# FP4 feed-forward stage: the gated add of y and x's scaling back move from VectorE to ScalarE and GpSimd, and the rstd steps move between two passes

### What does this kernel compute?

```python
def fp4_quant_dequant(x):
    xb = x.reshape(shape[:-1] + (shape[-1] // BLOCK, BLOCK))
    scale = jnp.max(jnp.abs(xb), axis=-1, keepdims=True) / 6.0
    scale = jnp.maximum(scale, jnp.float32(1e-12))
    xn = xb / scale
    idx = jnp.searchsorted(_MID, jnp.abs(xn))
    q = _GRID[idx] * jnp.sign(xn) * scale
    return q.reshape(shape)

def fp4_linear(x, w):
    return jnp.einsum('bsk,nk->bsn', fp4_quant_dequant(x), fp4_quant_dequant(w))
...
h = silu(fp4_linear(x, w_gate)) * fp4_linear(x, w_up)      # 704 columns
y = fp4_linear(h, w_down)                                   # 256 columns
```

### What does the change do?

ScalarE copies y of tile i - 2 out of PSUM, scaled by the gate, into one of two new buffers (y_copy); GpSimd adds the copy to the rows. VectorE does so for the last tile alone, as before. In the turns that round both x and h, VectorE's last step (scale_back) covers h's 704 columns alone, and GpSimd scales x's 256 columns back; in turns of x alone GpSimd does it too. VectorE's next block_scale waits for GpSimd's scaling (s_qx), since it overwrites the scales. TensorE's transposes of x wait for s_qx, and its products with the down weights wait for the copy of y (s_yc) instead of the add. The 13 rstd steps and the shift no longer stand in turn -1: they are spread over turns 1 and 2, seven each, between the steps of the pass.

```diff
--- before.py
+++ after.py
@@ -2512,7 +2512,7 @@
         "x_normed", "h", "scaled", "rounded", "row_shift", "zero_rows"))
     s_t, s_xqT, s_gu, s_silu, s_ht, s_hT = (sem(n) for n in (
         "x_turned", "xT", "gate_up", "silu", "h_turned", "hT"))
-    s_y, s_x, s_dve = (sem(n) for n in ("y", "x", "dve"))
+    s_y, s_x, s_dve, s_yc, s_qx = (sem(n) for n in ("y", "x", "dve", "y_copied", "x_rounded"))
     gate = g.gates[:, 7:8]
     rows_of = g.packed
     pairs = (NT - 6) // 2
@@ -2523,6 +2523,8 @@
     xqT = sb("xqT", [128, KC, ROWS], F32)
     silu = sb("silu", [ROWS, N3], F32)
     hT = sb("hT3", [128, HC, ROWS], F32)
+    y_copy = [sb(f"y_copy{i}", [ROWS, D], F32) for i in range(2)]
+    first_of = lambda t: Rounding(raw[:, 0:D], rounded[t][:, 0:D], *room)
 
     products = ps[:, 1:4, :].rearrange("p b n -> p (b n)")
     gate_up = (products[:, 0:N3], products[:, N3:2 * N3])
@@ -2540,7 +2542,7 @@
             def body(turn):
                 if tiled(turn.i - 2):
                     t = turn.i - 2
-                    held(sp, g, s_x, t + 1)
+                    held(sp, g, s_x, t + 2)
                     sp.dma_start(out_rows[bass.ds(t * ROWS, ROWS), :], rows_of.x[:, t, :]).then_inc(g.s_out, 16)
             skewed(Steps(sp, s_dve), 0, 2, NT + 1, pairs, body, start=3)
             held(sp, g, g.s_out, 16 * NT)
@@ -2566,6 +2568,10 @@
                     act.activation(hT[:, 0:4, :], ps[:, 5, 0:4 * ROWS].rearrange("p (c s) -> p c s", c=4), ACT.Copy)
                     act.activation(hT[:, 4:6, :], ps[:, 6, 0:2 * ROWS].rearrange("p (c s) -> p c s", c=2),
                                    ACT.Copy).then_inc(s_hT, 1)
+                if tiled(i - 2) and not (isinstance(i, int) and i == NT + 1):
+                    act.wait_ge(s_y, i - 1)
+                    at_least(act, s_x, i - 2)
+                    act.activation(y_copy[par][:, :], y(par), ACT.Identity, scale=gate).then_inc(s_yc, 1)
                 if tiled(i + 3):
                     normed_row(i + 3)
                 if tiled(i + 1):
@@ -2575,15 +2581,46 @@
                     act.activation(silu[:, :], gate_up[0], ACT.Silu).then_inc(s_silu, 1)
             skewed(Steps(act, s_dve), 0, -2, NT, pairs, body, start=3)
 
+        @block.gpsimd
+        def _(pool):
+            def body(turn):
+                i, par = turn.i, turn.u
+                if tiled(i - 2) and not (isinstance(i, int) and i == NT + 1):
+                    pool.wait_ge(s_yc, i - 1)
+                    if tiled(i):
+                        pool.wait_ge(s_hm, i + 1)
+                    pool.tensor_tensor(rows_of.x[:, i - 2, :], rows_of.x[:, i - 2, :], y_copy[par][:, :],
+                                       ALU.add).then_inc(s_x, 1)
+                if tiled(i + 2):
+                    t = first_of(par)
+
+                    pool.wait_ge(s_q, i + 3)
+                    at_least(pool, s_t, i + 1)
+                    pool.tensor_tensor(t.dst, t.scaled, t.wide(t.scale), ALU.mult).then_inc(s_qx, 1)
+            skewed(Steps(pool, s_dve), 0, -1, NT, pairs, body, start=3)
+
         @block.vector
         def _(dve):
             step = Steps(dve, s_dve)
-            for n, s in enumerate((s_xn, s_scaled, s_q)):
+            for n, s in enumerate((s_xn, s_scaled, s_q, s_qx, s_x)):
                 dve.memset(g.scratch_dve[0:1, 4 + n:5 + n], 0.0).then_inc(s, 1)
             last_stats(dve, g, step, g.by_batch, B - 1)
             for t in rounded:
                 dve.memset(t[:, WIDTH:PADDED], 0.0).then_inc(s_zero, 1)
             dve.memset(g.wd[LAST:128, HC - 1, :], 0.0).then_inc(s_zero, 1)
+
+            def counted(i, k):
+
+                n = (i - 1) * 7 + k if isinstance(i, int) else -1
+                if n == 0:
+                    dve.wait_ge(g.s_tiles[0], 16 * 6)
+                    dve.wait_ge(g.s_tiles[1], 16 * 3)
+                    dve.wait_ge(g.s_tiles[2], 16 * 3)
+                if 0 <= n < RSTD_PARTS:
+                    rstd_part(dve, g, step, rows_of, ROUNDED_AHEAD, NT, n)
+                elif n == RSTD_PARTS:
+                    step.sync()
+                    row_shift(dve, g, rows_of, ROUNDED_AHEAD, NT).then_inc(s_shift, 1)
 
             def body(turn):
                 i, par = turn.i, turn.u
@@ -2603,34 +2640,43 @@
                     at_least(dve, s_q, i + 2)
                     step(largest(dve, t))
                     step.sync()
+                    counted(i, 0)
+
+                    if rows:
+                        at_least(dve, s_qx, i + 2)
+                    elif isinstance(i, int) and i == NT - 2:
+                        dve.wait_ge(s_qx, NT)
                     step(block_scale(dve, t))
                     step.sync()
+                    counted(i, 1)
                     step(inverse_scale(dve, t))
                     step.sync()
+                    counted(i, 2)
                     scale_negated(dve, t).then_inc(s_scaled, 1)
                     dve.wait_ge(s_scaled, i + 3)
+                    counted(i, 3)
                     step(grid_step(dve, t))
                     step.sync()
+                    counted(i, 4)
                     step(onto_grid(dve, t))
                     step.sync()
-                    step(off_grid(dve, t))
-                    step.sync()
-
-                    if rows:
-                        at_least(dve, s_t, i + 1)
-                    if not isinstance(i, int) or i >= 2:
-                        dve.wait_ge(s_ht, i - 1)
-                    scale_back(dve, t).then_inc(s_q, 1)
-                if isinstance(i, int) and i == -1:
-                    dve.wait_ge(g.s_tiles[0], 16 * 6)
-                    dve.wait_ge(g.s_tiles[1], 16 * 3)
-                    dve.wait_ge(g.s_tiles[2], 16 * 3)
-                    row_rstd(dve, g, step, rows_of, ROUNDED_AHEAD, NT)
-                    row_shift(dve, g, rows_of, ROUNDED_AHEAD, NT).then_inc(s_shift, 1)
-                if tiled(i - 2):
-                    dve.wait_ge(s_y, i - 1)
-                    dve.scalar_tensor_tensor(out=rows_of.x[:, i - 2, :], in0=y(par),
-                                             scalar=gate, in1=rows_of.x[:, i - 2, :], op0=ALU.mult, op1=ALU.add).then_inc(s_x, 1)
+                    counted(i, 5)
+                    if hidden:
+                        step(off_grid(dve, t))
+                        step.sync()
+                        counted(i, 6)
+                        if not isinstance(i, int) or i >= 2:
+                            dve.wait_ge(s_ht, i - 1)
+                        h = Rounding(raw[:, D:WIDTH], rounded[par][:, D:WIDTH], *(n[:, first:] for n, first in zip(
+                            room, (D // QB, D // QB, D, D)))) if rows else t
+                        scale_back(dve, h).then_inc(s_q, 1)
+                    else:
+                        off_grid(dve, t).then_inc(s_q, 1)
+                if isinstance(i, int) and i == NT + 1:
+                    dve.wait_ge(s_y, NT)
+                    dve.wait_ge(s_x, NT)
+                    dve.scalar_tensor_tensor(out=rows_of.x[:, NT - 1, :], in0=y(par), scalar=gate,
+                                             in1=rows_of.x[:, NT - 1, :], op0=ALU.mult, op1=ALU.add).then_inc(s_x, 1)
             skewed(step, 2 * 6, -1, NT + 1, pairs, body, start=3)
             step.sync()
 
@@ -2640,7 +2686,7 @@
                 i, par = turn.i, turn.u
                 q = 1 - par
                 if tiled(i + 1):
-                    pe.wait_ge(s_q, i + 2)
+                    pe.wait_ge(s_qx, i + 2)
                     at_least(pe, s_xqT, i + 1)
                     for c in range(KC):
                         mm = pe.transpose(ps[:, 0, c * ROWS:(c + 1) * ROWS], rounded[q][:, c * 128:(c + 1) * 128],
@@ -2671,7 +2717,7 @@
                 if tiled(i - 1):
                     pe.wait_ge(s_hT, i)
                     if not (isinstance(i, int) and i < 3):
-                        pe.wait_ge(s_x, i - 2)
+                        pe.wait_ge(s_yc, i - 2)
                     for k in range(HC):
                         mm = pe.matmul(y(1 - par), hT[:, k, :], wd[:, k, :],
                                        start=(k == 0), stop=(k == HC - 1))
```

### Where does the old version spend its time?

How to read it: one execution, slowest core, us unless ns; L and a number is a source line. 1 busy time by engine, 2 the same in 40 slices (tenths; PEclk the granted TensorE clock), 3 DMA queues, 4 the chain that set the end, 5 groups by cost and what they waited for, 6 DMA issues and landing times. The chain is left out here.

```text
span 1381.6 us, 37331 instructions
## 1 busy us (share of the span) xinstructions
PE 1323.2 (96%) x12290; PEld 1013.7 (73%) x12290; DVE 1106.8 (80%) x3711; ACT 686.2 (50%) x1639; POOL 412.5 (30%) x580
## 2 busy tenths in 40 slices
PE   7899999999999999999999999999999999998998
PEld 5678888755667777776655578888888888986666
DVE  7798887688889998888778877677664886678997
ACT  2666767544345555555434356666663223442222
POOL 2333246444543344447134432332330000000000
PEclk9999999999999999999999999999999999999999
DMA  5634455231333333334111243333346451660000
GB/s 167 166 114 127 129 154 159 85 116 50 85 102 101 95 89 86 90 88 120 32 57 47 70 117 98 101 94 94 102 135 185 149 175 47 159 146 15 16 15 23
DMA packets 134461, 138.16 MB, mean 100 GB/s; under 512 B 38986, under 2 KB 121677, under 8 KB 134221
## 3 DMA queue, kind: packets, MB, share of 16 engines
q1 hardware_dynamic: 134332, 136.51, 34.8%
HBM read 100.98 MB, written 35.48 MB: 99 GB/s over the span
## 5 line engine op out<-in xcount | busy, mean ns | idle before, releaser
L1156 DVE TENSOR_REDUCE negm<-ps 112x1 f32<-112x375 f32 x512 | 260.3, 542 | 102.1 <-PE ps L1280 100.3
L1280 PE MATMUL ps<-kst,qst 96*112 96x375 f16 x768 | 240.3, 335 | 10.7 <-DVE negm L1156 5.6
L866 ACT ACTIVATE p<-ps 125x448 f32<-125x448 f32 x336 | 175.1, 545 | 84.6 <-PE ps L1308 71.5
L835 POOL TENSOR_TENSOR qst<-m_row,diag 16x448 f16<-16x448 f16 x128 | 128.3, 1030 | 274.4 <-ACT m_row L945 269.6
L1295 PE MATMUL ps<-qst,kst 112*125 112x224 f16 (+1 forms) x1152 | 206.5, 261 | 2.9 <-ACT p L866 1.7
L1295 PEld LDWEIGHTS ps<-qst,kst 112*125 112x125 f16 (+1 forms) x1152 | 149.5, 137 | 29.7 <-ACT p L866 3.6
L1809 PE MATMUL ps<-fw,xs_e 128*128 128x512 f16 x672 | 158.9, 379 | 0.0
L1140 DVE TENSOR_SCALAR ps<-ps 125x448 f32<-125x448 f32 x192 | 120.0, 629 | 29.0 <-PE ps L1295 28.9
L1152 DVE CUSTOM_DVE_ANT_0 with_mask<-ps,mask_add 112x375 f16<-112x375 f32 x256 | 134.2, 545 | 9.7 <-issue 8.2
L1280 PEld LDWEIGHTS ps<-kst,qst 96*112 96x112 f16 x768 | 96.0, 129 | 44.6 <-DVE negm L1156 14.4
L1203 PE MATMUL ps<-wkv_split,ctxT 128*125 128x256 f16 x864 | 118.5, 273 | 0.0
(11 more groups left out here) (264 smaller groups left out, 2615.7 us busy)
## 6 DMA issues: line engine op xcount, KB each, us to landing
k_split<-ks SPq DMA_DIRECT2D x48, 375.0 KB, 3.6
kst<-k_split SPq DMA_DIRECT2D x96, 187.5 KB, 2.9
fw<-in_w SPq DMA_DIRECT2D x16, 1024.0 KB, 7.3
qst<-q_split SPq DMA_DIRECT2D x96, 112.0 KB, 2.4
kst<-k_split SPq DMA_DIRECT2D x96, 93.8 KB, 2.7
stage<-in_ctxT SPq DMA_DIRECT2D x16, 375.0 KB, 4.0
rows<-x SPq DMA_DIRECT2D x48, 112.9 KB, 2.2
q_split<-qs SPq DMA_DIRECT2D x96, 56.0 KB, 2.7
```

The costliest lines, as they stand in the source:

```text
L835: pool.tensor_tensor(m_stack[q][m_rows, 4 * hg:4 * hg + 4, :], g.m_row[q][m_rows, :].rearrange("p (o s) -> p o s", o=1) .to_broadcast([n_m ...
L866: act.activation(p[p_of[hg]][kt], ps[0:KR, BK_ST + n % 2, 0:4 * S], ACT.Exp).then_inc(s_exp, 1)
L1156: dve.tensor_reduce(g.negm[1 - par][:, h:h + 1], scored, AX_X, ALU.max, negate=True).then_inc(s_max, 1)
L1280: mm = pe.matmul(ps[0:S, BK_S + h % 2, 0:SK], g.q_stack[q][0:96, h, :], g.k_stack[q][0:96, h // 2, :], start=True, stop=True)
```

### What were the times without the change?

| | before |
|---|---|
| median of 3 runs | 1387.66 us (1383.01 to 1391.0) |
| profiled execution: time, span | 1383.34 us, 1381.6 us |
| PE busy | 1323.2 us (96%) |
| DVE busy | 1106.8 us (80%) |
| ACT busy | 686.2 us (50%) |
| POOL busy | 412.5 us (30%) |
| mean granted clock of TensorE | 0.997 |

### What was predicted before the run?

VectorE, setting the pace at 8.72 us a tile, was to give way to TensorE at 8.37. Gains of 3.2 us over nine tiles and 0.3 at the end, opening nothing: -3.5 us, 1384.2 us, between 1380.3 and 1388.2.

### What happened to the run time?

New time over old: 0.9977, so close to no change.

The changed kernel takes 1383.14 us (median of 19 runs, 1380.41 to 1386.18), the kernel before 1385.70 us (19 runs). The ratio is 0.9977, with a 95% interval of 0.9966 to 0.9988: by it the kernel is about 3.2 us faster, within 0.5% (the medians themselves lie 2.56 us apart).

A forecast was written before the change was run, and what follows sets the result against it.

The forecast's parts named there:

- VectorE sets the pace before the change: Middle of the FP4 stage: VectorE's pass over 960 columns has no gap and sets the 8.72 us per tile.
- VectorE would need 8.0 us a turn and TensorE become the limit: Middle tiles after the change: VectorE needs some 8.0 us, TensorE limits, at most 0.35 us gained per tile.
- the moved add is worth 0.35 us a turn: VectorE's pass in the middle tiles: taking away the add of y saves about 0.35 us, by 8.72 against 8.37.
- the way to slower: GpSimd's two operations a tile (2 x 0.73 us) slow VectorE; a tile takes 0.7 us more, kernel about 1394; slower: 0.04.
- TensorE can follow at 8.37 or a little better: Middle tiles: TensorE's transposes can keep up with a step of 8.37 us, seen before tile 3, or slightly less.
- the size would be 3.2 us over nine turns: Tiles 3 to 12: at most 0.35 us gained per tile, 3.2 us over nine.
- the opening counts as nothing: Start of the stage: first h 2.5 us earlier, but some 2.6 us of rstd steps return between tiles 1 and 2.
- the end gains 0.3 us: End of the stage: the last silu and h come some 0.3 us sooner.

### Why the forecast came out, and where its reasoning failed

The kernel is faster by a ratio of 0.9977 (0.9966 to 0.9988), some 3.2 us; 3.5 were forecast. (The forecast of 1384.2 us started from 1387.66, the median of three early runs; the median of the kernel before over 19 runs is 1385.70.) **The main cause is that VectorE's last step covers 704 columns instead of 960**, since GpSimd scales x back. With the add of y left on VectorE and the rest of the change kept, that step took 0.892 us for 1.159 and a turn 8.45 us for 8.72, 2.36 us less in nine turns, and the FP4 stage, from its first transposes to its last add, 128.46 us for 132.34. That is more than the whole change gained (129.13). The spread of the rstd steps, which that run kept, is not the reason: with the whole change but these steps put back in one piece the stage took 128.88 us.

- *That VectorE sets the pace before the change* was right. The 0.27 us that the shorter last step took from its pass came back as 0.26 us a turn.
- *That VectorE would need 8.0 us a turn and TensorE become the limit* was wrong for this kernel: this is the step that failed. 8.0 us counted only what the change takes away, and put the collision of GpSimd's add with VectorE's steps at nothing. GpSimd's add of y begins inside one VectorE step and holds up the next, grid_step, which went from 0.66 to 1.03 us in the mean of seven turns. So VectorE's pass came to 8.43 us in the mean of nine and stayed without a gap, and TensorE's transposes started 0.13 to 0.14 us after x was ready, in turns of 8.42 us. Moving ScalarE's copy of y ahead of its other copies, with all work unchanged, took grid_step back to 0.66, put 0.22 us on another step instead, and made the turn 8.29 us and the stage 127.60. Where no step met the add, the predicted picture is there: in the last pass over 960 columns of that run VectorE took 8.03 us and TensorE's turn 8.28.
- *That the moved add is worth 0.35 us a turn* failed with it. With the scaling of x left on VectorE and the rest of the change kept, the turn was 8.72 us, as before the change: a step of VectorE, scale_negated, ran 0.43 us longer and ate the whole saving of 0.39 to 0.42. The collision stood in the forecast only as the way to slower, at the full length of both GpSimd operations a turn. It was there for one of the two, and for about half of that one's length.
- *That TensorE can follow at 8.37 or a little better* was right, though the 8.37 was itself a pace of VectorE (the transposes at 1281.56 us came 0.13 us after its pass was rounded): TensorE's own turn is 8.28, in the run with the early copy and in two early turns of the run with the rstd steps put back, where x lay ready 0.2 to 0.4 us before TensorE took it.
- *That the size would be 3.2 us over nine turns* came out at 2.66, for another reason than the one given: the predicted limit (8.37) and the measured pace (8.42) happen to lie close together. That the time came out well was in this part luck: the account of what sets the pace was not right.
- *That the opening counts as nothing* was right: h began 2.49 us earlier (6.75 for 9.24 after the first transposes), and 0.31 us of that were left at turn 3. GpSimd's scaling left x ready 0.70 us after VectorE's last step (1291.98 for 1291.28), where 0.9 was counted. With the rstd steps put back, turn 3 came 0.16 us earlier still and the stage took 128.88 us: spreading them over two passes gained nothing at this stage's end. In turn 2 one rstd step of 0.17 us also met the add and took 0.57.
- *That the end gains 0.3 us* was close: 0.24. The last h began 0.6 us sooner after turn 12 (6.74 for 7.32), and a step of the last pass, beside the add of tile 11, ran 0.32 us longer (1.21 for 0.89).

The granted clock was 1.00 in the middle turns of every kernel, so the turns are compared at one clock. The ratios to before of the kernels with the add left on VectorE (0.9970), with the early copy of y (0.9967) and of the change (0.9977) have intervals that overlap; their order is read from the stage in one profiled execution each, where the turns repeat to some hundredths of a us.

Open: with the early copy of y the add still met scale_negated in most turns, and VectorE's passes alternate between some 8.1 and 8.45 us, 8.28 in the mean, so what VectorE has to spare without any collision is seen in single passes alone (8.03 us). A place for the add that meets none in the whole stage was not tried, nor the scaling of x moved without the spread rstd steps.

The Trainium skill bears on this in "SBUF — State Buffer", section "Who interferes with whom": a VectorE instruction with two inputs in SBUF competes with a GpSimd instruction that reads SBUF, one in a two-port mode competes with GpSimd too, and the one that is issued second waits until the first is done. The traces agree, up to the last 0.15 us: scale_negated, with two inputs in SBUF, took 1.59 us for 1.16 where the add was issued first, and where it was issued before the add, the add took 1.10 us for 0.73. The same section of the Trainium skill says that a VectorE instruction with at most one input in SBUF, outside the two-port modes, does not compete. The product of silu and up, whose second input is in PSUM, took 0.88 us beside GpSimd's 0.62 us scaling, as without it; and with the early copy of y a reciprocal issued 0.05 us after the add took 0.53 us, as in the other passes. grid_step, which has one input in SBUF too, was held up; whether it runs in a two-port mode no run here shows.

### What carries over to other kernels?

Before work goes from VectorE to GpSimd, find the VectorE step that will be running or about to start at that time, not only the engine's free share: GpSimd's scaling of 128x256 cost VectorE nothing beside a product with one input in PSUM, and its add of 128x256 cost 0.22 to 0.43 us a turn in the mean beside scale_negated or grid_step, whose inputs are all in SBUF, at worst as much as the add had taken on VectorE itself. When two engines are both without a gap, neither busy shares nor the chain of waits say which one sets the pace; move one engine's start without changing its work, and see whether the turn follows. And move the parts of a change one at a time: here the scaling of x gave 0.26 of 0.30 us a turn, the add nothing, and the spread rstd steps nothing that the times show (1383.14 us, and 1383.45 with them in one piece).

### What did the runs show of the hardware that was not expected?

- Most VectorE instructions issued while GpSimd's add ran took longer, small and large: the integer grid_step on 960 columns (0.66 to 1.07 us), scale_negated (1.16 to 1.59), onto_grid on 704 columns (0.89 to 1.21), and an rstd step on 7 columns (0.17 to 0.57). Not all did: a reciprocal on 60 columns, issued 0.05 us into the add, kept its 0.53 us. The cost followed the moment of issue. With the early copy of y, scale_negated was issued 0.24 and 0.42 us after the add and took 1.50 and 1.23 us; taking off its 1.16, it began in both cases 0.15 us before the add's record ends (1309.14 and 1317.33). Issued 0.03 us before that end, it took 1.16.
- The product of silu and up was held up in neither order: in the changed kernel it was issued 0.16 us before GpSimd's scaling, and with the add of y left on VectorE 0.15 us after it in most turns, and took 0.88 us in both.
- The add itself took 0.64 to 0.73 us when it came first and 1.10 us in the mean when it began inside scale_negated, so in the changed kernel both engines lost time to one meeting.
- TensorE's granted clock fell after short waits in one run and not in another. With the add of y moved and x still scaled on VectorE, TensorE waited 1.09 us near the end, worked 0.88, and waited 0.96; in the product behind this the granted clock was 0.50 (1.2 GHz) from 1378 to 1381 us, and the product took 4.54 us. In the changed kernel waits of 0.90 and 0.96 us at the same place were followed by 2.86 us at 1.00 (2.4 GHz). Whether the difference between 0.90 and 1.09 us is the cause was not tried.
